# Later loads and bias rows of an attention kernel issued from GpSimd instead of SP

## The edit

GpSimd issues the second batch's later queries and, from then on, all loads of x rows, values, keys, queries and bias rows. SP keeps the loads of batch 0, the keys, the first query tile and the bias rows of batch 1, all moves and all stores. The later queries of batch 1 are now issued before GpSimd's first wait, where SP issued them after the first exponential. In the loop GpSimd takes the waits of a load at the start of a step and issues the load at its end. Batch 0 and 1 loads that stay on SP have semaphores of their own.

```diff
@@ SP, steady step
-            def load_batch(m, c):
...
             def step(m, c):
 
-                phase = c % C
                 pT_before, exp_now, out_now = count(m, c - 3), count(m, c + 1), count(m, c - LAG_STORE + 1)
...
-                if phase == 0 and exists(m, c + 2 * C):
-                    reach(klo_done, k_lo_before)
-                if phase == 1 and exists(m, c + 2 * C):
-                    reach(q_ready, q_before)
-                if phase == 2 and exists(m, c + 2 * C):
-                    reach(qlo_done, q_lo_before)
-                if phase == 3 and exists(m, c + 2 * C):
-                    reach(vlo_done, v_lo_before)
                 if exists(m, c - LAG_STORE):
                     reach(out_done, out_now)
...
                 move_probabilities(m, c)
-                load_batch(m, c)
                 store(m, c - LAG_STORE)
@@ SP, opening
-            sp.wait_ge(exp_done, 1)
-            move_probabilities(0, 0)
-            sp.dma_start(q_sb[:, 1, 1:, :, :].rearrange("p j n s -> p j (n s)"), x_t_rows[1, :, 1:, :]
-                         ).then_inc(q_loaded[1], 16)
-            sp.wait_ge(exp_done, 2)
-            move_probabilities(0, 1)
-            load(sp, x_sb[:, 0, :, :], x_p, 0, 0, x_loaded[0])
-            sp.wait_ge(exp_done, 3)
-            move_probabilities(0, 2)
-            load(sp, v_sb[:, 1, :, :], f_p, 1, 0, v_loaded[1])
-            sp.wait_ge(exp_done, 4)
-            move_probabilities(0, 3)
...
+            load_second_bias()
+            for c in range(4):
+                sp.wait_ge(exp_done, c + 1)
+                move_probabilities(0, c)
@@ GpSimd
+            def load_bias(m, b):
+
+                row = pool.value_load(stage_clean[0:1, bass.ds(2 * m + b, 1)], min_val=0, max_val=STAGES - 1)
+                pool.dma_start(bias[:, b % 2, :, :], embed_rows[bass.ds(row, 1), :, :]).then_inc(bias_loaded[b % 2], 16)
+
+            def load_waits(m, c):
+
+
+                phase = c % C
+                if phase == 0 and exists(m, c + 2 * C):
+                    wait(pool, klo_done, m, 8, c + C - 1)
+                if phase == 1 and exists(m, c):
+                    wait(pool, out_done, m, 8, c - 5)
+                if phase == 1 and exists(m, c + 2 * C):
+                    wait(pool, q_ready, m, 8, c - 1 + C - FIRST_Q)
+                if phase == 2 and exists(m, c + 2 * C):
+                    wait(pool, qlo_done, m, 8, c + 2)
+                if phase == 3 and exists(m, c + 2 * C):
+                    wait(pool, vlo_done, m, 8, c + 1)
...
             def step(m, c):
+                load_waits(m, c)
                 low_values(m, c + LEAD_V_LO)
                 add_bias(m, c + LEAD_BIAS)
-
+                load_batch(m, c)
+
+
+            pool.dma_start(q_sb[:, 1, 1:, :, :].rearrange("p j n s -> p j (n s)"), x_t_rows[1, :, 1:, :]
+                           ).then_inc(q_loaded[1], 16)
             pool.wait_ge(khi_done, POOL_K + 1)
...
             add_bias(0, 2)
             add_bias(0, 3)
+            load(pool, x_sb[:, 0, :, :], x_p, 0, 0, x_loaded[0])
             for n in range(C):
                 low_values(0, n)
+            load(pool, v_sb[:, 1, :, :], f_p, 1, 0, v_loaded[1])
             for n in range(C, 2 * C):
                 add_bias(0, n)
+
+            pool.wait_ge(klo_done, C - 1)
+            load(pool, k_sb[:, 0, :, :], f_t, 2, 0, k_loaded[0])
+            pool.wait_ge(qlo_done, C)
+            load(pool, q_sb[:, 0, :, :, :].rearrange("p j n s -> p j (n s)"), x_t_rows, 2, 0, q_loaded[0])
+            pool.wait_ge(q_ready, C - FIRST_Q)
+            load_bias(0, 2)
             low_values(0, 4)
             low_values(0, 5)
+            pool.wait_ge(vlo_done, C)
+            load(pool, v_sb[:, 0, :, :], f_p, 2, 0, v_loaded[0])
             add_bias(0, 8)
             low_values(0, 6)
             add_bias(0, 9)
+            load_waits(0, 4)
+            load_batch(0, 4)
+            load_waits(0, 5)
+            load_batch(0, 5)
             run_steps(pool, step, first=OPENING)
```

More of the change, by code:

```diff
@@ L105, in attention @@
     first_k_loaded = [sem(f"first_k_loaded{n}") for n in range(C)]
+    first_v_loaded = sem("first_v_loaded")
+    first_bias_ready = sem("first_bias_ready")
     second_q_loaded = sem("second_q_loaded")
+    second_k_loaded = sem("second_k_loaded")
+    second_bias_loaded = sem("second_bias_loaded")
     first_q_loaded = [sem(f"first_q_loaded{n}") for n in range(C)]
@@ L189, in store, with load_second_bias @@
                                  ).then_inc(stored[c % 4], 16)
-            def load_bias(m, b):
-                row = sp.value_load(stage_clean[0:1, bass.ds(2 * m + b, 1)], min_val=0, max_val=STAGES - 1)
-                sp.dma_start(bias[:, b % 2, :, :], embed_rows[bass.ds(row, 1), :, :]).then_inc(bias_loaded[b % 2], 16)
-            def load_batch(m, c):
-                b, phase = c // C, c % C
-                if phase == 0 and exists(m, c + 2 * C):
-                    load(sp, k_sb[:, b % 2, :, :], f_t, b + 2, m, k_loaded[b % 2])
-                if phase == 1 and exists(m, c):
-                    load(sp, x_sb[:, b % 2, :, :], x_p, b, m, x_loaded[b % 2])
-                if phase == 1 and exists(m, c + 2 * C):
-                    load_bias(m, b + 2)
-                if phase == 2 and exists(m, c + 2 * C):
-                    load(sp, q_sb[:, b % 2, :, :, :].rearrange("p j n s -> p j (n s)"), x_t_rows, b + 2, m,
-                         q_loaded[b % 2])
-                if phase == 3 and exists(m, c + 2 * C):
-                    load(sp, v_sb[:, b % 2, :, :], f_p, b + 2, m, v_loaded[b % 2])
+            def load_second_bias():
+                row = sp.value_load(stage_clean[0:1, 1:2], min_val=0, max_val=STAGES - 1)
+                sp.dma_start(bias[:, 1, :, :], embed_rows[bass.ds(row, 1), :, :]).then_inc(second_bias_loaded, 16)
             def step(m, c):
-                phase = c % C
                 pT_before, exp_now, out_now = count(m, c - 3), count(m, c + 1), count(m, c - LAG_STORE + 1)
-                k_lo_before, q_before = count(m, c + C - 1), count(m, c - 1 + C - FIRST_Q)
-                q_lo_before, v_lo_before = count(m, c + 2), count(m, c + 1)
-                if phase == 0 and exists(m, c + 2 * C):
-                    reach(klo_done, k_lo_before)
-                if phase == 1 and exists(m, c + 2 * C):
-                    reach(q_ready, q_before)
-                if phase == 2 and exists(m, c + 2 * C):
-                    reach(qlo_done, q_lo_before)
-                if phase == 3 and exists(m, c + 2 * C):
-                    reach(vlo_done, v_lo_before)
                 if exists(m, c - LAG_STORE):
@@ L254, in _ @@
             load_first_queries(3)
-            load(sp, v_sb[:, 0, :, :], f_p, 0, 0, v_loaded[0])
-            load(sp, k_sb[:, 1, :, :], f_t, 1, 0, k_loaded[1])
+            load(sp, v_sb[:, 0, :, :], f_p, 0, 0, first_v_loaded)
+            load(sp, k_sb[:, 1, :, :], f_t, 1, 0, second_k_loaded)
             sp.dma_start(q_sb[:, 1, 0, :, :], x_t[1, :, 0, :, :]).then_inc(second_q_loaded, 16)
             sp.wait_ge(stage_ready, 1)
-            load_bias(0, 1)
-            sp.wait_ge(exp_done, 1)
-            move_probabilities(0, 0)
-            sp.dma_start(q_sb[:, 1, 1:, :, :].rearrange("p j n s -> p j (n s)"), x_t_rows[1, :, 1:, :]
-                         ).then_inc(q_loaded[1], 16)
-            sp.wait_ge(exp_done, 2)
-            move_probabilities(0, 1)
-            load(sp, x_sb[:, 0, :, :], x_p, 0, 0, x_loaded[0])
-            sp.wait_ge(exp_done, 3)
-            move_probabilities(0, 2)
-            load(sp, v_sb[:, 1, :, :], f_p, 1, 0, v_loaded[1])
-            sp.wait_ge(exp_done, 4)
-            move_probabilities(0, 3)
[L274 to L280, removed]
+            load_second_bias()
+            for c in range(4):
+                sp.wait_ge(exp_done, c + 1)
+                move_probabilities(0, c)
             sp.wait_ge(pT_done, 1)
@@ L283, in _ @@
             move_probabilities(0, 4)
-            sp.wait_ge(vlo_done, C)
-            load(sp, v_sb[:, 0, :, :], f_p, 2, 0, v_loaded[0])
             sp.wait_ge(out_done, 1)
             store(0, 0)
-            sp.wait_ge(klo_done, 2 * C - 1)
-            load_batch(0, 4)
             run_steps(sp, step, first=OPENING_SP)
@@ L304, in add_bias @@
                 if opening(m, c, C - 1):
-                    pool.wait_ge(bias_loaded[0], 16)
+                    pool.wait_ge(first_bias_ready, 1)
                     pool.wait_ge(first_q_loaded[j], 16)
                 elif opening(m, c, C):
-                    pool.wait_ge(bias_loaded[1], 16)
+                    pool.wait_ge(second_bias_loaded, 16)
                     pool.wait_ge(second_q_loaded, 16)
@@ L312, in add_bias @@
                 elif j == 0:
-                    wait(pool, bias_loaded[b % 2], m, 16, 16 * (b // 2 + 1))
+                    wait(pool, bias_loaded[b % 2], m, 16, 16 * (b // 2))
```

(31 more changed lines are left out.)

## The computation

```python
def ref(query, key, value, braak_embed, braak_stages):      # all float32
    bias = braak_embed[braak_stages][..., None]             # one value per query row, by stage
    q = query + bias
    attn = jnp.einsum('bsd,btd->bst', q, key)
    attn = jax.nn.softmax(attn, axis=-1)
    return jnp.einsum('bst,btd->bsd', attn, value)

# x (32, 512, 512), f (32, 512, 512), stages (32,) in 0..5, embed (6, 512)
out = x + ref(x, f, f, embed, stages)
```

## Baseline

| What | Before |
|---|---|
| median of 3 runs (lowest to highest) | 714.18 us (713.97 to 714.47) |
| the profiled execution, and its span | 713.15 us, 711.3 us |
| TensorE (PE) busy | 703.5 us, 99% |
| VectorE (DVE), ScalarE (ACT), GpSimd (POOL) busy | 522.8, 365.8, 334.3 us |
| mean rate of all DMA | 295 GB/s, DMA engines 96% to 99% busy in most slices |
| landing of one move of 64 KB (median) | 5.3 us |
| landing of 1024 KB of keys, queries (median) | 9.0, 9.0 us |
| chain of waits, by engine | PE 93%, DMA 1%, SP's queue 1%, DVE 1% |

### Its profile

One profiled execution on the slowest core, in us unless ns is written; L12 is line 12 of the kernel. 1 busy time (PEld: TensorE's weight loads), 2 busy tenths in 40 slices (PEclk: granted clock), 3 DMA queues, 4 the chain that ended last, 5 costly groups with the idle time before them and its releaser, 6 DMA issues.

```text
span 711.3 us, 11760 instructions
## 1 busy us (share of the span) xinstructions
PE 703.5 (99%) x3083; PEld 580.2 (82%) x3083; DVE 522.8 (73%) x906; ACT 365.8 (51%) x771; POOL 334.3 (47%) x261
## 2 busy tenths in 40 slices
PE   8999999999999999999999999999999999999998
PEld 6788888888888888888888888888888888888886
DVE  5888777677767777777777677777767776777675
ACT  5556555455545544554555455545544554555441
POOL 4566544445454355445454543554444545435520
PEclk9999999999999999999999999999999999999999
DMA  7999999999999999999999999999999999999834
GB/s 283 324 343 344 326 277 293 323 311 283 286 334 297 291 297 325 288 297 312 307 294 286 310 306 308 290 298 303 318 295 266 313 314 323 288 285 317 269 99 169
DMA packets 116235, 209.71 MB, mean 295 GB/s; under 512 B 13046, under 2 KB 78582, under 8 KB 100220
## 3 DMA queue, kind: packets, MB, share of 16 engines
q1 hardware_dynamic: 116220, 209.53, 96.0%
HBM read 142.37 MB, written 33.55 MB: 247 GB/s over the span
## 4 chain that ended last, share of the span: by engine, by line
PE 93%; DMA 1%; SPq 1%; DVE 1%; issue 0%; ACT 0%; DVEq 0%
PE ps_o L600 47%; PE ps_s L600 46%; DMA pb_sb<-p_sb 1%; SPq L183 1%; DVE ps_pT L501 0%; DVE o_sb L513 0%; DVE k_lo L463 0%; SPq L152 0%; DVE pT_lo L463 0%; DVE negmax L485 0%; SPq L188 0%; ACT p_sb L395 0%; DVE rowinv L493 0%; DVEq L137 0%; DVE q_lo L463 0%
## 5 line engine op out<-in xcount | busy, mean ns | idle before, releaser
L324 POOL TENSOR_TENSOR v_lo<-v_sb,v_hi 128x512 fp32r<-128x512 f32 x128 | 168.7, 1319 | 244.0 <-ACT v_hi L380 244.0
L395 ACT ACTIVATE p_sb<-ps_s,negmax 128x512 f32<-128x512 f32 x128 | 87.9, 687 | 317.4 <-DVE negmax L485 317.4
L317 POOL TENSOR_TENSOR q_sb<-q_sb,bias 128x512 f32<-128x512 f32 x126 | 168.6, 1340 | 103.1 <-DMA q_sb<-in_x_t 100.7
L485 DVE TENSOR_REDUCE negmax<-ps_s 128x1 f32<-128x512 f32 x128 | 88.4, 691 | 151.6 <-PE ps_s L600 151.6
L600 PE MATMUL ps_s<-k_hi,q_lo 128*128 128x512 f32 x512 | 137.7, 390 | 0.2 <-DVE q_lo L463 0.2
L600 PE MATMUL ps_o<-v_hi,pT_hi 128*128 128x512 f32 x512 | 137.0, 389 | 0.9 <-ACT pT_hi L388 0.9
L600 PE MATMUL ps_s<-k_hi,q_hi 128*128 128x512 f32 x512 | 137.6, 390 | 0.0
L600 PE MATMUL ps_s<-k_lo,q_hi 128*128 128x512 f32 x512 | 137.5, 389 | 0.1
L600 PE MATMUL ps_o<-v_lo,pT_hi 128*128 128x512 f32 x512 | 136.9, 389 | 0.0
L600 PE MATMUL ps_o<-v_hi,pT_lo 128*128 128x512 f32 x512 | 136.8, 389 | 0.0
L600 PEld LDWEIGHTS ps_o<-v_hi,pT_hi 128*128 128x128 f32 x512 | 96.0, 188 | 21.2 <-ACT pT_hi L388 1.3
(11 more groups left out here) (32 smaller groups left out, 295.7 us busy)
## 6 DMA issues: line engine op xcount, KB each, us to landing
v_sb<-in_fside SPq DMA_DIRECT2D x32, 1024.0 KB, 8.9
pb_sb<-p_sb SPq DMA_DIRECT2D x512, 64.0 KB, 5.3
x_sb<-in_x SPq DMA_DIRECT2D x32, 1024.0 KB, 8.3
out<-o_sb SPq DMA_DIRECT2D x128, 256.0 KB, 8.7
k_sb<-in_fside_t SPq DMA_DIRECT2D x31, 1024.0 KB, 9.0
q_sb<-in_x_t SPq DMA_DIRECT2D x30, 1024.0 KB, 9.0
bias<-in_embed_rows SPq DMA_DIRECT2D x31, 256.0 KB, 7.8
k_sb<-in_fside_first SPq DMA_DIRECT2D x4, 256.0 KB, 4.0
```

Of the source, the lines that this page charges most:

```text
L317: pool.tensor_tensor(tile, tile, rows, ALU.add).then_inc(q_ready, 1)
L324: pool.tensor_tensor(v_lo[:, half, n, :], v_sb[:, half, n, :], v_hi[:, half, n, :].bitcast(F32), ALU.subtract).then_inc(vlo_done, 1)
L395: act.activation(p_sb[:, c % 4, :], ps_s[c % 4][:, :], ACT.Exp, bias=negmax[:, c % 4:c % 4 + 1], accum_out=rowsum[:, c % 4:c % 4 + 1]).the ...
L485: dve.reduce_max(negmax[:, c % 4:c % 4 + 1], ps_s[c % 4][:, :], axis=AX.X, negate=True).then_inc(max_done, 1)
```

## A guess before measuring

The prediction took almost the whole span to be bound by TensorE's matmuls, with only the opening to change: 714.2 - 1.0 (moves landing sooner) + 0.8 (early query load) = 714.0 us, range 712.4 to 716.6 us.

## On the chip

The kernel now needs 1.7% more time.

The changed kernel takes 725.72 us (median of 4 runs, 722.77 to 728.94) against 714.08 us before (median of 4, 713.44 to 714.47). The ratio is 1.0169, with a 95% interval of 1.0146 to 1.0192: it is slower by 1.7%. Its runs lie 6.2 us apart, those of before 1.0 us. The profiled execution took 722.77 us, the fastest of the four, with a span of 721.1 us; the span before was 711.3 us, so this trace shows 9.8 us of the loss.

A forecast was written before the change was run, and what follows sets the result against it.

The forecast's parts named there:

- no change as the likeliest: Whole kernel: chance 0.41 for within 0.2%, against 0.27 for faster and 0.32 for slower by over 0.2%.
- idea of the pace: Steady part, 176 to 264 us: TensorE always busy, 390 matmuls at 0.2256 us each; 3072 make 693 us.
- idea of GpSimd's time: Steady part: five issues in four steps, 1 to 2 us each, fit GpSimd's idle time (busy 2.6 of 5.4 us).
- with the loads in another queue the moves should land sooner, which gives back about 1.0 us: Opening, 20 to 32 us: moves shared SP's queue with large loads; separating them should give back about 1.0 us.
- the steady part to stay as it is: Steady part: no change expected; TensorE has no idle time, GpSimd has room, the DMA engines move the same bytes.
- The load at the start: Start: the second batch's later queries, 768 KB, now run beside the first keys and queries; counted as 0.8 us lost.
- The strongest way to be slower: Start: all 768 KB come ahead of the first tiles, 3.1 us at 255 GB/s, little gained from moves: 716.5 us.

The follow-up runs named there:

- both edits: The changed kernel with the second batch's later queries loaded after GpSimd's first two bias additions, and three GpSimd waits added in the opening: 723.17 us, ratio 1.0145.

## Afterwards

### Why the prediction was wrong

It gave 714.0 us (712.4 to 716.6 us) and no change as the likeliest; measured were 725.72 us, 11.6 us more than before. Its idea of the pace held: TensorE does 390 matmuls in 88.00 us in undisturbed stretches of both kernels. So did its idea of GpSimd's time: an issue keeps GpSimd 0.53 to 0.58 us (the first one 0.70), below the estimated 1 to 2 us, GpSimd is busy 407.2 us instead of 334.3, and ScalarE waits for its queries 0.7 us in all.

**The main cause is that the loads now run against the moves, from a queue of their own and issued ahead of them, the very thing from which the prediction expected a gain.** The step that failed is: "with the loads in another queue the moves should land sooner, which gives back about 1.0 us". While SP issued all, each load was issued in the same queue 2.5 to 4.6 us after the first move of its step. In a queue of its own, and issued 0.8 us ahead of the first move as GpSimd's step happened to fall, it takes the same sixteen DMA engines together with them. The first tile's moves took 8.4 us instead of 4.2 to the last landing; in the loop single tiles took up to 13.7 us, instead of 10.4. VectorE waited 27.8 us for moves instead of 5.4, and since it works in order, its low parts and with them TensorE came late.

That it is the loads beside the moves is seen across the kernels. In the four whose opening loads GpSimd issued, early load or not, with waits for VectorE or not, the first tile's moves had landed at 23.4 to 23.9 us; in the four in which SP issued them, at 17.7 to 18.7 us. 6.2 of the 9.8 us of the profiled run were lost by the fifth tile. For the opening this rests on the traces: no run gave these loads to GpSimd and placed them behind the moves.

For the loop it was tried. With the loop's loads alone given to GpSimd, and the opening as before, the kernel took 721.57 us against 713.99, a ratio of 1.0092, though 7.7 us of its profiled run lie where the loads pass from SP to GpSimd, which the changed kernel has no counterpart to, and 2.3 us behind it. With these loads issued one GpSimd operation later, behind the moves, it took 715.50 us against 712.81, a ratio of 1.0039, and the median move landed in 4.1 us against 5.3: there the predicted gain does appear, but a few moves up to 11.5 us still eat it up. The place in time made this difference with the queue the same. Most of it is the one stall where the loads change hands: away from there the two profiled runs lost 2.4 and 1.6 us, so how much of the changed kernel's own 3.6 us in the loop a later issue would save is open. What loads issued ahead of the moves would do in SP's own queue was not tried. With the same loads on ScalarE, in a second queue of the hardware and issued at about the time of the first move, the stall where the loads change hands was there too (720.25 us, TensorE idle 4.15 us at 59.7 us). So it needs no software queue; and as it was gone with GpSimd's queue and the later issue, a second queue alone does not make it. The Trainium skill, in "DMA: Bandwidth & Descriptors", section "SWDGE vs HWDGE vs iDMA", says that an engine keeps the two kinds of queue apart and goes round between them; the late moves beside GpSimd's loads agree with that, though which packet went when is not shown here.

**The loop was not as it was.** The prediction expected "the steady part to stay as it is" because TensorE had no idle time there and GpSimd had much. That looked at the engines' room and not at the moves' room: in the trace before, moves had landed just in time for the transpose (within 0.2 us of it) in 9 of 122 tiles. A wait for moves of 5.4 us in all looks like slack, and it was the sign of having none. 3.6 of the 9.8 us of the profiled run were lost after the opening.

**The load at the start was put at 0.8 us and put the first matmul off by 1.6.** The first queries landed at 8.5 us instead of 5.6, and TensorE's first real matmul came at 10.03 instead of 8.44 us. With this load moved back to after GpSimd's second addition it came at 8.55 us; but the kernel still took 724.86 us, no less than the changed one within the noise, as the load then fell on the first moves (9.6 us). The strongest way to be slower that the prediction named, all 768 KB ahead of the first tiles, was thus only a small part of the loss.

**VectorE's hold-ups behind GpSimd were not in the prediction at all.** Low parts of 0.68 us took 4.90, 3.50 and 3.71 us in the changed kernel's opening. With three waits that make GpSimd stand aside there, the kernel took 717.83 us, 7.9 us less. This is the second cause, but its own share is not settled and seems to be less than that: the first moves landed no sooner with the waits (23.4 us for 23.5), only 2.8 us of the hold-ups lay on the chain of waits, and of the 5.0 us between the two profiled runs 2.2 us came by the thirteenth tile, the rest in the loop, which is the same in both. And with the load at the start moved back as well the kernel took 723.17 us, with no low part over 2.21 us: there the first moves took 9.7 us and landed at 23.6 us, TensorE had done its scores and was idle for 4.53 us, and then it ran for 5.8 us at the lower clock. So the loss comes without long hold-ups as well. The delays hide one another, and which of them counts changes with every shift of a few us; the spread of the runs (722.77 to 728.94 us, against 1.0 us before) is of a piece with that.

What stays open: why in some tiles a few of the 64 landings lag. The last one came up to 6.5 us after nine tenths of its tile's in the changed kernel and 5.0 to 6.8 in the others with GpSimd's queue, 3.4 us in the kernel before and 2.7 us with ScalarE's queue. That ties it to GpSimd's queue, and no more. Open too is why the loop's late moves cost the changed kernel 3.6 us and the one with GpSimd's waits about 1.2. The Trainium skill, in "DMA: Bandwidth & Descriptors", section "Latency and other measured facts", says that two of the sixteen engines are usually slower and guesses at the descriptor rings of GpSimd's queue; the traces here agree that a few pieces lag, but it is not shown of which engines.

### What to carry to other kernels

A single queue can also keep an order that the chain depends on: with the loads issued behind the moves in it no tile's moves took over 10.4 us here, with the loads in another queue and ahead of the moves up to 13.7 us. Before large loads leave the queue of small transfers on which the chain depends, ask how little slack those have at their consumer, and place the loads behind them in time, since the queue no longer does it. An engine with half its time free is no argument for giving it the issues: here its place in time, some 4 us earlier than SP's, made more than half of what the loop's loads cost (a ratio of 1.0092 with it and 1.0039 without, most of the difference in one stall). And a cost that one edit takes away can come back with the next: moving the load at the start back cost 5.3 us once GpSimd stood aside, because TensorE then ran out of scores before the moves had landed.

### What the runs showed of the hardware

- GpSimd can keep VectorE out for a whole run of its operations. VectorE's low part at 17.22 us asked during the first of four low-value operations of GpSimd, each 1.25 to 1.31 us, and ended at 22.12 us, when GpSimd had turned to issuing a load. In the trace before, a low part of queries or keys began some fifteen times during a GpSimd operation that another followed at once, and took at most 1.83 us; in the changed kernel's trace this happened 4 times, and 3 times VectorE was kept out until the next issue of a DMA. An issue does not always let it in: in the kernel with the loop's loads issued later, this low part lies over three GpSimd operations and an issue between them:

```profile
543.47 5.33 DVE L517 TENSOR_TENSOR q_lo<-q_sb,q_hi 128x512 fp32r<-128x512 f32 x1
```

  What decides it was not found. With waits of GpSimd between the operations no low part took over 1.8 us in one kernel and one took 2.21 us in the other; but without such waits, too, none took over 1.83 us in the kernel with SP's opening and the loop's loads issued as in the changed kernel, nor in the one with them on ScalarE. The Trainium skill, in "SBUF — State Buffer", section "SBUF: two separate sides", says that the port the two share is locked for one whole instruction by whichever starts first; here VectorE was kept out over four, and by the profile the low part of 5.33 us had begun 0.4 us before the first GpSimd operation that lies over it, so it did not go by who began first there.
- A TensorE that has been idle for 2.2 us in the changed kernel, and for 4.5 us in the one with both edits, comes back at the lower of the clock's two levels, 1.2 GHz: matmuls 0.43 us apart instead of 0.23. In the changed kernel's window from 20 to 32 us the granted clock was 0.86 in the mean, so (1 - 0.86) x 12 = 1.7 us of work were lost on top of the idle time. Most of it was hidden there: TensorE had to wait another 1.55 us for a low part of VectorE after it, and went on at the higher level. With both edits it worked at the lower level from 25.07 to 30.87 us, with no idle time after it. The window of that kernel from 20 to 32 us shows it, with the clock at 0.72:

```profile
20.00:32.00 12.00, 7.47 (x22) 5.57 (x21) 8.21 (x14) 4.97 (x10) 8.54 (x9) 0.72 0.84 231
```

- Moving only the place of a DMA issue by about 4 us in each step changed the median landing of 64 KB moves from 5.4 to 4.1 us (loads 0.8 us ahead of the first move, or 3.3 us behind it), with the same queues and the same bytes.
